# Batch attention: the output product ahead of the mix on TensorE

### What does this kernel compute?

```python
hn = layernorm(x, ln1_w, ln1_b)
qkv = hn @ in_proj_w.T + in_proj_b
q, k, v = jnp.split(qkv, 3, axis=-1)            # heads of 8
scores = jnp.einsum('sbnd,tbnd->bnst', q, k) / np.sqrt(HEAD_DIM)
scores = jnp.where(causal[None, None], scores, -jnp.inf)
probs = jax.nn.softmax(scores, axis=-1)
attn = jnp.einsum('bnst,tbnd->sbnd', probs, v).reshape(s, b, h)
attn = attn @ out_proj_w.T + out_proj_b
x1 = x + attn
hn2 = layernorm(x1, ln2_w, ln2_b).reshape(s * b, h)
logits = hn2 @ router_w.T
```

### What does the change do?

TensorE issues `output(g - 3)` directly behind `scores(g)`, ahead of the work for the next step and of `mix(g - 2)`; before, it was the last thing of each group. The operations and the orders of the other engines stay.

```diff
@@ -2846,6 +2846,8 @@
                         pe.wait_ge(q_ready, f + 1)
                         pe.wait_ge(k_ready, 2 * f + 2)
                     scores(g, s, v)
+                    if not first or s >= 3:
+                        output(g - 3)
                     if not last:
                         if s == 0:
                             turn(f + 1)
@@ -2856,8 +2858,6 @@
                         turn_rows(f - 3)
                     if back:
                         mix(g - 2)
-                    if not first or s >= 3:
-                        output(g - 3)
```

### Where does the old version spend its time?

One profiled execution on the slowest core, in us unless ns is written; L12 is line 12 of the kernel. 1 busy time (PEld: TensorE's weight loads), 2 busy tenths in 40 slices (PEclk: granted clock), 3 DMA queues, 4 the chain that ended last, 5 costly groups with the idle time before them and its releaser, 6 DMA issues. The chain is left out here.

```text
span 2136.7 us, 51405 instructions
## 1 busy us (share of the span) xinstructions
PE 1804.7 (84%) x16114; PEld 1460.4 (68%) x16147; DVE 1400.0 (66%) x5687; ACT 1377.3 (64%) x3428; POOL 1105.6 (52%) x1349
## 2 busy tenths in 40 slices
PE   7799999999999988989995788886688989489883
PEld 5555555555555557889995677775578888269873
DVE  1377878887878764854322699995577666646653
ACT  3588888888888844334553588886577666248762
POOL 2133333333333313156675788875387777347776
PEclk9899999999999988999998799998899888679997
DMA  6899999999999942035664122222212022466661
GB/s 201 286 287 321 313 309 310 320 305 320 306 317 309 313 140 87 1 111 177 183 197 130 30 58 60 59 56 49 71 31 50 21 50 41 69 165 211 194 179 43
DMA packets 227704, 356.83 MB, mean 167 GB/s; under 512 B 58579, under 2 KB 174299, under 8 KB 226929
## 3 DMA queue, kind: packets, MB, share of 16 engines
q1 hardware_dynamic: 190480, 308.52, 45.8%
q0 software_dynamic: 16304, 34.74, 6.9%
q10 hardware_dynamic: 20656, 10.29, 1.7%
HBM read 164.39 MB, written 146.44 MB: 145 GB/s over the span
## 5 line engine op out<-in xcount | busy, mean ns | idle before, releaser
L183 POOL TENSOR_SCALAR_AFFINE_SELECT heads_raw_relative<-heads_raw_relative 128x508 f32<-128x508 f32 x256 | 166.7, 675 | 501.0 <-ACT heads_raw_relative L568 457.9
L568 ACT COPY heads_raw_relative<-heads_rel_bank 128x768 f32<-128x768 f32 x247 | 198.7, 804 | 122.8 <-PE heads_rel_bank L463 122.7
L492 PE MATMUL attend_turn_bank<-ident,attend_score 128*128 128x128 f32 x1536 | 231.2, 286 | 21.3 <-ACT attend_prob_t L574 20.0
L492 PEld LDWEIGHTS attend_turn_bank<-ident,attend_score 128*128 128x128 f32 x1536 | 163.5, 142 | 117.8 <-ACT attend_prob_t L574 69.1
L574 ACT ACTIVATE attend_prob_t<-attend_turn_bank 128x384 f32<-128x384 f32 x512 | 224.8, 500 | 6.6 <-PE attend_turn_bank L492 6.6
L578 ACT ACTIVATE attend_score<-attend_score,attend_extreme 128x128 f32<-128x128 f32 x512 | 215.7, 421 | 9.1 <-DVE attend_extreme L625 8.8
L625 DVE CUSTOM_DVE_ANT_0 attend_score<-attend_score_bank,heads_relative 128x256 f32<-128x256 f32 x512 | 214.5, 419 | 0.0
L622 DVE CUSTOM_DVE_ANT_0 attend_score<-attend_score_bank,heads_relative 128x128 f32<-128x128 f32 x512 | 146.2, 286 | 75.3 <-PE attend_score_bank L463 50.2
L631 DVE TENSOR_SCALAR attend_score<-attend_score,attend_extreme 128x256 f32<-128x256 f32 x512 | 195.1, 381 | 0.0
L1406 POOL DMA_INDIRECT moe_route_rows_sb<-tokens,moe_taken x154 | 145.8, 947 | 70.4 <-PE moe_route_bank L1428 42.3
L463 PE MATMUL attend_score_bank<-heads_qk 32*128 32x256 f32 x1024 | 155.8, 381 | 0.0
(11 more groups left out here) (422 smaller groups left out, 5348.1 us busy)
## 6 DMA issues: line engine op xcount, KB each, us to landing
shear<-heads_raw_relative SPq DMA_DIRECT2D x128, 768.0 KB, 7.7
heads_relative<-shear SPq DMA_DIRECT2D x128, 768.0 KB
duo_w_now<-moe_w SPq DMA_DIRECT2D x182, 129.0 KB
moe_route_w_now<-moe_w SPq DMA_DIRECT2D x154, 129.0 KB
expert_out<-moe_route_y ACTq DMA_DIRECT2D x38, 256.0 KB
qk_heads<-heads_qk_out SPq DMA_DIRECT2D x32, 256.0 KB, 4.0
heads_qk<-qk_heads SPq DMA_DIRECT2D x128, 64.0 KB
pair_rows<-groups SPq DMA_DIRECT2D x16, 260.0 KB, 7.8
```

Of the source, the lines that this page charges most:

```text
L183: m = nc.gpsimd.affine_select(out=future, in_=future, compare_op=ALU.is_ge, fill=-BIG, base=1 - P, pattern=[[0, QUAD], [1, P - 1]], channe ...
L492: mm = nc.tensor.transpose(bank[:, j * P:(j + 1) * P], score[:, (h - LAG) % RING, j * P:(j + 1) * P], c.ident[:, :])
L568: nc.scalar.copy(raw[:, ring, 2 * half:2 * half + 2, :], r_bank[:, :, 0:W]).then_inc(rel_moved, 1)
```

### What were the times without the change?

| | |
|---|---|
| median of three runs | 2129.52 us (2129.21 to 2136.19) |
| profiled execution | 2138.46 us, span 2136.7 us |
| the stage of the change | about 1500 to 1830 us of the span |
| PE, DVE, ACT, POOL busy, whole span | 84%, 66%, 64%, 52% |
| granted TensorE clock, mean | 0.932 |

### Faster or slower?

Slower: a run takes 1.1% more time than it did.

| | before | after |
|---|---|---|
| median | 2129.41 us (2121.88 to 2139.55) | 2153.8 us (2147.95 to 2158.55) |
| profiled execution | 2138.46 us | 2151.04 us |
| mean granted clock of it | 0.932 | 0.937 |

The changed kernel is slower by 1.08% (ratio 1.0108, 95% interval 1.0083 to 1.0133), which is 23 us. The forecast was 2146 us, in a range of 2122 to 2178 us.

The account below looks back on a forecast made before the run. The prediction took TensorE as the engine nearest its limit, busy 17 to 18 us of every 19 to 20. A 24 us loss less an 8 us gain gave +16 us on 2129.5, about 2146 us, range 2122 to 2178.

Parts of the forecast that it names:

- The new wait in the second group: Second group: the output product, moved ahead, waits about 1.7 us for batch_out_t from ACT, in 14 steps: 24 us lost.
- The gain in the fourth group: Fourth group, ahead of the mix: the output product fills some 0.5 us of the 1.82 us wait, in 15 steps: 8 us.
- The sum: Whole kernel: 24 us lost in the second group and 8 us gained in the fourth make +16 us on 2129.5.
- a second slow stretch behind the new wait: TensorE's clock after the second group's wait: if it brings another slow stretch, the time nears 2180 us.
- the slow stretches might vanish with a shorter wait in the fourth group: Fourth-group wait down to 1.3 us: clock stays full, last eight steps regain about 3 us each, 24 us; about 2120 us.

### Why was the prediction right in direction, and where its sum was off?

**The main cause.** The changed kernel lost 23 us by the ratio of 1.0108 (medians 2129.41 and 2153.8 us) because, in the second of the four groups of each step, the output product was put ahead of the value product and the projections, and it needs a tile (batch_out_t) that ACT finishes late. TensorE stood idle for 1.92 us there in a step at full clock. The later matmuls that were ready could not pass: in the trace the value product starts 0.3 us behind the output product, though its input batch_hn had been written by 1692.9, two microseconds before either started. The Trainium skill, "TensorE: Matmul & The Clock Gate", section "Step-by-step: what each phase is for", says that matmuls stay in program order and only weight loads are pulled ahead; by that rule the wait holds up all that stands behind it, and the trace agrees with its 1.92 us. With only this placement kept the kernel took 1.0134 times the time of before and had the same step of 19.44 us at full clock; with only this placement taken back it took 0.9966 times that time (interval 0.9928 to 1.0003), and its step at full clock was the 17.44 us of the kernel before. Bringing ACT's copy forward in the changed kernel, by moving 1.26 us of its work behind it, took 1.17 us off the wait and 1.17 us off the step; the same move in the kernel before took nothing off its step (17.58 for 17.44 us).

**The new wait in the second group: right.** The prediction read it from two views: where the scores end on TensorE, and where the copy ends on ACT. That gave 1.7 us in 14 steps, 24 us. In the trace twelve of the fourteen steps have it, with 1.70 to 1.92 us; one has 0.58 us, and one, which begins at the lower clock, has none. Together they are 22.5 us. For a step at full clock 1.7 us was a little small: the rows used came from a step that began at the lower clock, and there the copy starts 1.58 us after the scores of the second group, against 1.78 us in a step of the kernel before that ran at full clock (1604.22 and 1606.00).

**The gain in the fourth group: this is the step that failed.** The prediction saw rightly that the output product brings the router scores with it and that these need a tile of ACT's too, so that only part of the wait can be filled. It then booked 0.5 us a step, 8 us in all, as if all that TensorE does earlier there shortened the step. The wait shrank by 0.27 us (1.72 to 1.45 us), and a step at full clock got none of it. The scores of the next step need queries which ACT places behind its exponents, and these wait for DVE. DVE in turn works without a pause from the scores of the third group on: it centres them, places keys, adds and sums, and centres the scores of the fourth group, which were ready 0.9 us before it came to them. The kernel before shows this tie, on DVE, on ACT and on TensorE:

```profile
1593.23 0.69 DVE L3003 TENSOR_REDUCE batch_peak<-batch_s_bank 128x16 f32<-128x512 f32 x1 [0.16 <-PE batch_s_bank L2799]
1593.96 0.69 DVE L3005 TENSOR_TENSOR batch_centred<-batch_s_bank,batch_peak 128x512 f32<-128x512 f32 x1
1594.56 1.52 DVE L2990 TENSOR_SCALAR batch_k_blocks<-batch_k_bank,fixed_of_a,batch_k_shift 128x512 f32<-128x512 f32 x2
...
1597.29 0.67 DVE L3003 TENSOR_REDUCE batch_peak<-batch_s_bank 128x16 f32<-128x512 f32 x1
1598.00 0.69 DVE L3005 TENSOR_TENSOR batch_centred<-batch_s_bank,batch_peak 128x512 f32<-128x512 f32 x1
```

```profile
1598.79 0.63 ACT L2915 ACTIVATE batch_e_x<-batch_centred 128x512 f32<-128x512 f32 x1 [0.71 <-DVE batch_centred L3005]
1599.32 1.43 ACT L2903 ACTIVATE batch_q_blocks<-batch_q_bank,batch_q_shift,batch_of_b 128x512 f32<-128x512 f32 x2
```

```profile
1592.14 1.05 PE L2799 MATMUL batch_s_bank<-batch_k_blocks,batch_q_blocks 128*128 128x128 f32 x8
...
1595.36 1.05 PE L2799 MATMUL batch_s_bank<-batch_k_blocks,batch_q_blocks 128*128 128x128 f32 x8
...
1600.81 0.39 PE L2796 MATMUL batch_s_bank<-batch_causal,batch_ident_bf 128*128 128x512 bf16 x1
```

The queries end at 1600.75 and the scores begin at 1600.81. No wait is put down to them, since TensorE's work ran until the same moment; whatever it finishes earlier only brings the wait to light, and in the changed kernel it is there with 0.38 us. Three more readings say the same. From the start of the third group's scores to the first matmul for the next step's scores it is 8.67 us in the kernel before (1592.14 to 1600.81), in the changed kernel (1680.07 to 1688.74) and in the one with the product early everywhere but in the second group (1590.49 to 1599.16). The step of the last of these stays at 17.44 us. And early steps of the kernel before, which have no router scores, take 17.44 us too (L2784 at 1548.10 and 1565.54), with a wait of 1.34 us for the queries in place of the matmuls that are missing. So TensorE did not limit this end of the step at full clock, though it was busy for 18.18 of 20 us; a chain from TensorE over DVE and ACT and back did. Whether a shorter DVE part would shorten the step was not tried. Nor is it settled whether some of the 8 us came in through the clock: with the product early everywhere but in the second group the kernel took 2119.55 us beside 2120.75 us, and the interval of that ratio reaches from a gain of 0.7% to no change.

**The sum.** At full clock it is 2.01 us a step where the prediction had about 1.1 to 1.2. Over 14 steps that is 28 us, against 16 forecast; the measured 23 us (18 to 28 us by the interval) lies between. That it came nearer to the forecast than the steps at full clock do is luck: the sum had no term for the clock.

**The clock: named as open, and it moved both ways.** The prediction feared a second slow stretch behind the new wait, and saw as the other way out that the slow stretches might vanish with a shorter wait in the fourth group. Neither came alone. Behind the new wait of 1.92 us the clock fell in three steps: the projection that starts at 1696.52 takes 1.91 us for two matmuls where it takes 1.02 at full clock. Behind the wait of the fourth group, now 1.45 us, slow stretches did not vanish; they came in seven of the twelve steps that have it, but later. The mix just behind it runs at full clock, and the scores of the next step do not:

```profile
1727.90 1.03 PE L2763 MATMUL batch_x_bank<-batch_router_now,batch_zt 128*128 128x8 f32 x8 [1.45 <-ACT batch_zt L2933]
...
1729.09 1.06 PE L2823 MATMUL batch_o_bank<-batch_prob_t,batch_v_blocks 128*128 128x128 f32 x8
...
1731.37 1.91 PE L2799 MATMUL batch_s_bank<-batch_k_blocks,batch_q_blocks 128*128 128x128 f32 x8
```

Four steps of this kind take 20.48 us, 1.03 us more than at full clock, as the slower work also fills the wait of 0.38 us for the queries and 0.17 us of the one in the second group. In the kernel before the slow stretch began with the mix and cost more: six steps in a row took 20.35 us for 17.44. In the two traces, from the second to the sixteenth start of L2784, the stage grew by 14.9 us (269.5 to 284.4 us) where the steps at full clock would make about 26 us (14 differences between starts, of which the first is only 0.45 us longer and the second 1.64), so some 11 us came back in this pair, mostly in the steps with slow stretches. How much of the measured 23 us the clock took off over all executions is not settled: executions of the kernel before differ by more, from 2109 us at a mean clock of 0.946 to 2139 us at 0.931.

### What carries over to other kernels?

Before an operation is moved up as filler for one wait, read in every slot where the move applies when its own input is ready, on the engine that makes it: here one slot of four lost 1.92 us a step, and the others gained nothing in a step at full clock. An idle stretch on the busiest engine is worth filling only if the next operations on it are not tied elsewhere; look for operands that land within a tenth of a microsecond of the moment the engine comes free, for there a second wait is hidden. Follow such a tie back through the other engines until one of them is found that works without a pause. And take step lengths from steps at one clock level, or the sum mixes two kernels.

### What did the runs show of the hardware?

The granted clock of TensorE went to its lower level (0.50 of full speed, 1.2 GHz) behind idle stretches of under 2 us (in the kernel after also some 2 us behind one of 1.45 us), and not always: in the kernel before the waits of 1.72 us that ended at 1598.13 and 1615.57 were followed by full clock, the one that ended at 1579.18 by about 3 us at the lower level, and waits of 1.82 to 1.85 us by slow stretches in eight successive steps. Behind the first of these the granted clock was 1.00 until 1656 and 0.50 from 1657 to 1662. Six steps between the eight waits took 20.35 us, 2.91 us more than a step at full clock, which is more than the idle stretch itself. The pattern repeated with this period to the end of the stage; before it began, three steps of the same kernel took 17.44 us with the same work. In the same trace the clock also fell without such an idle stretch: from 1642.5 to 1646 it was 0.53 on average, behind 3.63 us of 32 matmuls that are one column wide (L2777, from 1638.22), in which the engine counts as busy throughout. What starts the repeating pattern was not tried.
